# A five-layer decoder on two lanes: router logits straight in rows, epsilon inside the aggregation, another merge of the lanes

## The edit

The three routers lose the turn back: T itself is now the stationary operand, one 128x128 block for each sequence, and the weight's 4, 8 or 6 columns are moved over it, so the logits come out with tokens on the partitions. The copy on ScalarE and the second product on TensorE go away; the biases are laid out as rows and added by VectorE in the instruction that read the logits already. The statistics get a third group of (0, 0, 128 * epsilon), written once at the start, and the aggregation of the six layer norms reads 9 numbers instead of 6, so that its variance contains epsilon; the addition of line 936 goes away and GpSimd reads the variance itself. Each sequence's aggregation waits for its own statistics, and five empty instructions (`apart`) go away: three on TensorE ahead of the turns back, one on VectorE before the statistics and one between them and the aggregation. The strings of all engines are new: TensorE's has 79 letters where it had 66, and the first layer's dt product comes before the B and C product.

```
-            def gates(g, k, lhsT, step):
-                for b in range(GB):
-                    last = mm(bank[g][k][32 * b:32 * b + 32, 0:P], lhsT, T[g][:, b, :], start=True, stop=True)
+            def gates(g, k, weights, count, step):
+                for b in range(GB):
+                    last = mm(bank[g][k][:, b * count:(b + 1) * count], T[g][:, b, :], weights[:, 0:count],
+                              start=True, stop=True)
                 last.then_inc(sig(step, g), 1)
-            def gates_back(g, k, step):
-                tr(bank[g][k][:, 0:GATES], gT[g], ident[0:GATES, 0:GATES]).then_inc(sig(step, g), 1)
...
-                m_xt, m_dtt, m_bc, m_dt, *halves(m_xs, 0), *halves(m_xs, 1), m_gram, m_z, m_xhr,
+                m_xt, m_dt, m_bc, *halves(m_xs, 0), *halves(m_xs, 1), m_gram, m_z, m_xhr,
...
-                f_xt, f_gt, f_gate_rows, f_prob_t, f_spread, f_gather, f_rows,
+                f_xt, f_gates, f_prob_t, f_spread, f_gather, f_rows,
...
-                e_xt, e_gt, *halves(e_up, 0), e_gate_rows, *halves(e_up, 1), ...
+                e_xt, e_gates, *halves(e_up, 0), *halves(e_up, 1), ...
...
-            def moments(g, src, pre):
-                for b in range(GB):
-                    last = dve.bn_stats(st6[g][:, b, :], src[:, b, :])
-                last.then_inc(sig(f"{pre}_stats", g), 1)
-                dve.wait_ge(*at(g, f"{pre}_stats"))
-                apart(dve)
-                for b in range(GB):
-                    last = dve.bn_aggr(mv[g][:, b, :], st6[g][:, b, :])
+            def moments(g, src, pre, groups=6):
+                for b in range(GB):
+                    dve.bn_stats(st9[g][:, b, 0:6], src[:, b, :]).then_inc(sig(f"{pre}_stats{b}", g), 1)
+                for b in range(GB):
+                    dve.wait_ge(*at(g, f"{pre}_stats{b}"))
+                    last = dve.bn_aggr(mv[g][:, b, :], st9[g][:, b, 0:groups])
                 return last
...
-                    dve.tensor_scalar(sm[7][g][:, 0:GB], mv[g][:, :, 1], LN_EPS, None, ALU.add)\
-                        .then_inc(sig(f"n{n}_eps", g), 1)
...
-                dve.tensor_copy(lg, gate_rows(g, 3, NE1)).then_inc(sig("e_g_sb", g), 1)
+                dve.tensor_tensor(sm[0][g][:, 0:n], bank[g][3][:, 0:n], piece["bg"], ALU.add).then_inc(sig("e_g_sb", g), 1)
...
-                m_xt, move(gT_of, 3, "m_dtt_sb", "m_dtt", piece["dtb"][0:GATES], rows=GATES, cols=P),
-                move(tile_of(1), 0, "m_bc_sb", "m_bc"), m_dt_exp, ...
+                m_xt, move(tile_of(1), 0, "m_bc_sb", "m_bc"), m_dt_exp, ...
...
+                    pool.tensor_tensor(sm[6][g][:, 0:GB], mv[g][:, :, 1], neg_half[:], ALU.pow)\
+                        .then_inc(sig(f"n{n}_rstd", g), 1)
```

More of the change, by code:

```diff
@@ L49 @@
 STACK_BANKS = (1, 0, 2, 3)
-GATES = 32 * GB
 MASKED = -1e30
-N_CONSTANTS = 3
+N_CONSTANTS = 3 + 2 * 2
 N_DERIVED = 3
@@ L62 @@
                "own_col": NE0 * GB, "own_quarter": 4, "own_row": 2 * GB, "before": NE1 * NE1,
-               "normw": 1, "D2": NC, "convb": NC, "dtb": 1, "xbq0": 1, "xbk0": 1,
-               "xbq1": 1, "xbk1": 1, "bg": 1, "b1": NE1 * FT1},
+               "normw": 1, "D2": NC, "convb": NC, "dtb": GB * HS, "xbq0": 1, "xbk0": 1,
+               "xbq1": 1, "xbk1": 1, "bg": GB * NE1, "b1": NE1 * FT1},
     "mamba": {"dtT": 32, "inT": 4 * P, "bc": 2 * P},
@@ L79 @@
 SEQUENCES = {
-    "act": "m_xt_sb m_dtt_sb m_bc_sb m_dt_exp m_dt_ln m_u0 m_u1 m_tanh m_rd1 m_tz m_l0 m_l1 c_kt_sb "
+    "act": "m_xt_sb m_bc_sb m_dt_exp m_dt_ln m_u0 m_u1 m_tanh m_rd1 m_tz m_l0 m_l1 c_kt_sb "
            "x_k_sb x_k_h c_xt_sb c_q_sb c_exp0 c_exp1 c_ot_sb "
-           "f_xt_sb f_gt_sb f_gexp f_xi_sb1 f_act0 f_act1 f_act2 f_act3 f_y_sb0 f_y_sb1 f_add_sb "
+           "f_xt_sb f_gexp f_xi_sb1 f_act0 f_act1 f_act2 f_act3 f_y_sb0 f_y_sb1 f_add_sb "
            "l_xt_sb l_ek l_v l_eq l_at_sb x_xt_sb x_q_sb x_q_h x_qs1 x_qs0 x_qs2 x_qs3 x_sum x_at_sb "
-           "e_xt_sb e_gt_sb e_tanh",
-    "mamba_pe": "m_xt m_dtt m_bc m_dt m_xs0 m_xs1 m_gram m_z m_xhr m_seg0 m_seg1 c_kt x_k m_yb0 m_yb1 m_out",
-    "mamba_dve": "m_stats m_moments m_sq m_ms m_norm0 m_norm1 m_dt_sb m_dt_neg"
+           "e_xt_sb e_tanh",
+    "mamba_pe": "m_xt m_dt m_bc m_xs0 m_xs1 m_gram m_z m_xhr m_seg0 m_seg1 c_kt x_k m_yb0 m_yb1 m_out",
+    "mamba_dve": "m_stats0 m_stats1 m_moments m_sq m_ms m_norm0 m_norm1 m_dt_sb m_dt_neg"
                  " m_dt_one m_dt_den m_dt_rec"
@@ L89 @@
                  " m_skip0 m_skip1 m_gate",
-    "norm_dve": " ".join(f"n{n}_res n{n}_stats n{n}_mom n{n}_eps n{n}_row0 n{n}_row1" for n in range(6)),
+    "norm_dve": " ".join(f"n{n}_res n{n}_stats0 n{n}_stats1 n{n}_mom n{n}_row0 n{n}_row1" for n in range(6)),
     "pool": "m_rstd m_twice m_rd0 x_k_r1 x_k_m x_k_l n0_rstd c_mask c_resid n1_rstd f_scat n2_rstd l_resid "
@@ L94 @@
     "cross_dve": "c_max c_rsum c_pt_sb",
-    "choice_pe": "f_xt f_gt f_g f_pt f_bc f_xi f_rows f_up0 f_up1 f_t0 f_t1 f_up2 f_up3 f_t2 f_t3"
+    "choice_pe": "f_xt f_g f_pt f_bc f_xi f_rows f_up0 f_up1 f_t0 f_t1 f_up2 f_up3 f_t2 f_t3"
                  " f_down0 f_down1 f_add",
@@ L103 @@
     "heads_dve": "x_v_sb x_q_r1 x_q_m x_q_l x_nm_h x_nm_l x_rden x_att",
-    "mixture_pe": "e_xt e_gt e_g e_ct e_b2",
+    "mixture_pe": "e_xt e_g e_ct e_b2",
     "mixture_dve": "e_g_sb e_above e_equal e_tied e_rank1 e_rank e_sel e_half e_mean e_far e_comb e_ct_sb e_acc0",
@@ L113 @@
 READERS = {
-    "m_xt": (0, "m_xt_sb"), "m_dtt": (3, "m_dtt_sb"), "m_xs0": (1, "m_u0"), "m_dt": (3, "m_dt_sb"),
+    "m_xt": (0, "m_xt_sb"), "m_xs0": (1, "m_u0"), "m_dt": (3, "m_dt_sb"),
     "m_xs1": (2, "m_u1"), "m_bc": (0, "m_bc_sb"), "m_gram": (0, "m_gram_sb"), "m_z": (3, "m_sz"),
@@ L119 @@
     "c_ot": (1, "c_ot_sb"), "c_out": (0, "n1_res"),
-    "f_xt": (1, "f_xt_sb"), "f_gt": (0, "f_gt_sb"), "f_g": (1, "f_gsub"), "f_pt": (0, "f_pt_sb"),
+    "f_xt": (1, "f_xt_sb"), "f_g": (1, "f_gsub"), "f_pt": (0, "f_pt_sb"),
     "f_bc": (1, "f_onehot"), "f_xi": (2, "f_xi_sb1"), "f_rows": (3, "f_rows_sb"), "f_up0": (1, "f_act0"),
@@ L129 @@
     "x_rows": (0, "x_att"), "x_at": (1, "x_at_sb"), "x_out": (2, "n4_res"),
-    "e_xt": (1, "e_xt_sb"), "e_gt": (2, "e_gt_sb"), "e_g": (3, "e_g_sb"), "e_ct": (2, "e_ct_sb"),
+    "e_xt": (1, "e_xt_sb"), "e_g": (3, "e_g_sb"), "e_ct": (2, "e_ct_sb"),
     "e_b2": (2, "e_acc0"),
@@ L138 @@
 TURNS = {
-    "sp": "00110101",
+    "sp": "10010101",
     "pe":
-        "0bb000000010101111000000011011aaaa101010111010cc01cccccccc0cc0c0ccc1011cccc1cccc10100ggg000101001g00"
-        "01000000000010g101111111101100111111110111010ff0ffffff1hh1100hh10101ff100gg0g01110ff101101b1b1bb0100"
-        "01000ff0f1011010111ddddd01000100000100100000000000100010101111010111111111111111111111",
+        "00000100111001100011000011bb0111101100100dd01dd110dd01dddd01dd1dddddddddddddddd1dd01dd00100000h00000"
+        "00010011011110011001111101111111110d1ddd00d1d0101hhh0h101cccccc10010ggggg000110ee010fff0111a01bb1bbb"
+        "1bb01c0001000ff0ff10111011011ddd10dd100001000000010011111011111111101000001001001101010111111",
     "dve":
-        "0001010000010010100110111010010010101000100110011010010111010111100110111000011010011101011100010010"
-        "00011111111100001010010010000100110111111111",
+        "0010100010101000101100110110100110001001100101010011011000111100111110010111000011100101010110000010"
+        "00011111111100001011101011000010101101011101",
     "act":
-        "0000001010001001001111110101011000011110010110000101101101011011010100001111110000000001110111110100"
-        "0100001011111111",
-    "pool": "0011100001010010111100011100101101",
+        "0000010010101001111001110011001101011100000111010101110001110100000011111100000000011111011110100001"
+        "0111101011",
+    "pool": "0011001010000111110110011001010101",
 }
@@ L280, in decoder @@
         B16 = [A03[g][:, 0, 0:W // 2].bitcast(BF16) for g in range(LANES)]
-        gT = [HTW[g][0:GATES, 0, 0:P] for g in range(LANES)]
         cT = [HTW[g][0:NE1, 1, 0:W] for g in range(LANES)]
@@ L288, in decoder @@
         NMP = [lane(f"NMP{n}_", [NH, W], BF16) for n in range(2)]
-        st6, mv = lane("st6", [P, GB, 6]), lane("mv", [P, GB, 2])
+        st9, mv = lane("st9_", [P, GB, 9]), lane("mv", [P, GB, 2])
         sm = [lane(f"sm{n}_", [P, 64]) for n in range(8)]
@@ L315, in gate_rows @@
         def gate_rows(g, k, count):
-            return bank[g][k][:, 0:GATES].rearrange("p (b e) -> p b e", b=GB)[:, :, 0:count]
+            return bank[g][k][:, 0:GB * count].rearrange("p (b e) -> p b e", b=GB)
         def chosen(g, b):
@@ L454, in m_xt, with m_dt @@
                 to_c(g, 0, R[g], "m_xt", [f"m_norm{b}" for b in range(GB)])
-            def m_dtt(g):
+            def m_dt(g):
                 if g == 1:
@@ L459, in m_dtt @@
                 pe.wait_ge(*at(g, "m_xt_sb"))
-                gates(g, 3, piece["dtT"], "m_dtt")
+                gates(g, 3, piece["dtT"], HS, "m_dt")
             def m_xs(c, n):
@@ L474, in m_xs @@
```

(58 more changed lines are left out.)

## What the kernel has to compute

```
x = _layernorm(x + mamba(x))            # _rmsnorm, dt = softplus(dt_raw + dt_bias) for 4 heads
x = _layernorm(x + cross_attention(x, ctx))
x = _layernorm(x + expert_choice(x))    # scores = x @ gate_w, 8 experts; softmax; top_k over the tokens
x = _layernorm(x + linear_attention(x))
x = _layernorm(x + cross_attention_16_heads(x, ctx))
x = _layernorm(x + mixture(x))          # gate_logits = x @ Wg + bg, 6 experts; top 2 of them
_layernorm: (x - mean) * rsqrt(var + 1e-5) over the 128 channels
_rmsnorm:   x * rsqrt(mean(x * x) + 1e-6) * w
```

## The kernel as it stood

| | before |
|---|---|
| time, median of 3 runs (lowest to highest) | 164.14 us (163.83 to 164.57) |
| profiled execution: span of the slowest core (of all cores) | 161.2 us (159.3 to 161.2) |
| PE busy | 138.7 us (86%), 1212 matmuls |
| of them line 422, results that nobody reads | 19.1 us, 66 matmuls |
| DVE busy | 97.6 us (61%) |
| ACT busy | 73.3 us (46%) |
| POOL busy | 33.3 us (21%) |
| granted clock, median of the two dies | 0.991 and 0.994 |
| chain that ended last, by engine | PE 49%, issue 23%, DVE 16%, DMA 3%, POOL 3%, ACT 2% |

### Its profile

How to read it: one execution, slowest core, us unless ns; L and a number is a source line. 1 busy time by engine, 2 the same in 40 slices (tenths; PEclk the granted TensorE clock), 3 DMA queues, 4 the chain that set the end, 5 groups by cost and what they waited for, 6 DMA issues and landing times.

```text
span 161.2 us, 3209 instructions; the slowest of 8 cores (159.3 to 161.2 us)
## 1 busy us (share of the span) xinstructions
PE 138.7 (86%) x1212; PEld 94.0 (58%) x1212; DVE 97.6 (61%) x344; ACT 73.3 (46%) x163; POOL 33.3 (21%) x56
## 2 busy tenths in 40 slices
PE   0299999979977999889999988998899799999960
PEld 0248666636524555667568456666446378978850
DVE  1457067876768945874435768598922445757572
ACT  3035678946033069203362143535478756435400
POOL 0303523752440054001630150100000300101001
PEclk9999999999999999999999999999999999999997
DMA  5989999983430000000000000000000000000101
GB/s 77 319 161 329 307 350 312 354 285 99 118 98 0 4 0 0 6 0 0 6 0 4 0 0 0 0 4 0 4 8 4 2 0 0 4 0 0 33 0 33
DMA packets 5046, 11.77 MB, mean 73 GB/s; under 512 B 546, under 2 KB 3560, under 8 KB 4648
## 3 DMA queue, kind: packets, MB, share of 16 engines
q1 hardware_dynamic: 5032, 11.58, 23.8%
HBM read 10.49 MB, written 1.05 MB: 72 GB/s over the span
## 4 chain that ended last, share of the span: by engine, by line
PE 49%; issue 23%; DVE 16%; DMA 3%; POOL 3%; ACT 2%; SPq 0%; DVEq 0%; POOLq 0%; ACTq 0%
PE bank L859 5%; PE bank L469 5%; PE bank L632 5%; PE bank L878 3%; DMA w_mamba<-in_w_mamba 3%; PE bank L429 3%; POOL sm L1542 3%; PE bank L661 3%; PE bank L434 3%; PE bank L422 3%; PE bank L511 2%; DVE X L944 2%; PE bank L644 2%; DVE small L1144 2%; PE bank L440 2%
## 5 line engine op out<-in xcount | busy, mean ns | idle before, releaser
L1542 POOL TENSOR_TENSOR sm<-sm,neg_half 128x2 f32<-128x2 f32 x14 | 10.1, 724 | 104.8 <-DVE sm L936 93.9
L422 PE MATMUL bank<-w_shapes 128*128 128x512 bf16 x66 | 19.1, 389 | 0.0
L1509 ACT ACTIVATE HF<-bank,w_shapes 128x256 f32<-128x256 f32 x24 | 10.0, 470 | 8.5 <-PE bank L859 6.7
L859 PE MATMUL bank<-T,w_mixture 128*128 128x256 f32 x48 | 13.0, 390 | 0.0
L1360 ACT ACTIVATE A<-bank 128x256 f32<-128x256 f32 (+1 forms) x14 | 5.3, 381 | 16.4 <-PE bank L661 8.6
L878 PE MATMUL bank<-w_mixture,HF 128*128 128x128 f32 x96 | 12.4, 277 | 0.0
L878 PEld LDWEIGHTS bank<-w_mixture,HF 128*128 128x128 f32 x96 | 12.0, 191 | 0.5 <-issue 0.2
L916 DVE TENSOR_REDUCE sm<-bank 128x4 f32<-128x512 f32 (+2 forms) x20 | 11.1, 604 | 2.0 <-PE bank L444 1.1
L944 DVE TENSOR_SCALAR X<-R,mv,sm 128x128 f32<-128x128 f32 x24 | 8.0, 399 | 5.0 <-POOL sm L1542 5.0
L1360 ACT ACTIVATE T<-bank 128x256 f32<-128x256 f32 x10 | 3.8, 383 | 15.3 <-PE bank L429 15.3
L1177 DVE COPY HID<-bank 128x512 f32<-128x512 f32 x8 | 5.4, 681 | 8.1 <-PE bank L644 8.1
(11 more groups left out here) (224 smaller groups left out, 281.8 us busy)
## 6 DMA issues: line engine op xcount, KB each, us to landing
w_choice<-in_w_choice SPq DMA_DIRECT2D x1, 2064.0 KB, 14.9
w_choice_down<-in_w_choice_down SPq DMA_DIRECT2D x1, 2048.0 KB, 19.2
w_mixture<-in_w_mixture SPq DMA_DIRECT2D x1, 1552.0 KB, 24.7
KS<-k_parts SPq DMA_DIRECT2D x4, 192.0 KB, 3.2
w_select<-in_w_select SPq DMA_DIRECT2D x1, 672.0 KB, 21.0
w_conv<-in_w_conv SPq DMA_DIRECT2D x1, 512.0 KB, 6.3
k_parts<-KPART SPq DMA_DIRECT2D x4, 128.0 KB, 4.0
w_mamba<-in_w_mamba SPq DMA_DIRECT2D x1, 400.0 KB, 5.5
```

The lines of the kernel that those rows point to most:

```text
L422: mm(bank[g][k][:], dense[:, 0:P], dense, start=True, stop=True)
L859: last = mm(bank[g][e % 2][:, f * W:(f + 1) * W], we1[:, e, f * P:(f + 1) * P], flat(T[g]), start=True, stop=True)
L1509: act.activation(HFW[g][:, e % 4, f * W:(f + 1) * W], bank[g][e % 2][:, f * W:(f + 1) * W], ACT.Gelu, bias=piece["b1"][:, FT1 * e + f:FT1 ...
L1542: pool.tensor_tensor(sm[6][g][:, first:first + GB], sm[7][g][:, 0:GB], neg_half[:], ALU.pow)\
```

## Measured

The edit saved 2.9% of the run time.

The kernel takes 159.19 us (median of 4 runs, 158.65 to 160.11) where the kernel before takes 164.31 us; the ratio is 0.971, with an interval from 0.968 to 0.974. That is 5.1 us less, faster than the forecast of 162.0 us and outside its range.

The account below looks back on a forecast made before the run. Latency of small dependent steps around routers and norms was taken to set the time, TensorE bounding only parts. Terms 0.7 + 0.2 + 1.2 = 2.1 us took 164.14 to 162.0 us, range 160.4 to 163.8.

Parts of the forecast that it names:

- The expert choice's router: Round from first product to VectorE's read: 1.15 us becomes 0.45 us; both lanes need it, so 0.7 us less.
- The dt product: First layer's dt product loses the same kind of round, but the convolution beside it keeps TensorE busy: 0.2 us less.
- The mixture's router: Router in the mixture, running beside the up products: no gain, beyond a little work of TensorE.
- The norms: Six norms per lane lose the 0.27 us epsilon addition, at most 1.6 us, plus finer waits; partly covered, counted 1.2 us.
- The third group: Extra group in each norm's aggregation, 0.26 us for two before: should add a few hundredths each time.
- The new order as the way to a slower kernel: Unread matmuls or the other lane's step delay the chain in five or six places: 165.2 us; slower by over 0.5%: 0.07.

## Review

### Why the prediction was right or wrong

The two lanes are called A and B here. The direction was right, and so was its reason for the norms and for the expert choice's router: small dependent steps set the time there, and removing them shortens it. It was not the reason in the mixture, where the gain is TensorE's own time and the forecast had nothing. The size was wrong, 2.1 us forecast and 5.1 us measured.

**The main cause.** The shorter code makes the kernel faster, and not the new order of the lanes. With all of the new code in the old order the kernel took 160.13 us, beside 164.38 us for the kernel before, which is 4.25 of the 5.1 us; the new order with the old code took 165.19 us, 0.8 us more than before. In the old order the three new routers, with the four constants that the change writes at the start, are worth 2.5 us (161.84 us) and the norms 1.7 us; the new order adds the last 0.9 us (159.19 against 160.13 us, with ranges of times that overlap, but median spans of the eight cores of 154.6 to 156.0 us against 156.7 to 157.5 us).

**The expert choice's router: 0.7 us, forecast as one round of 1.15 us becoming 0.45 us.** The round became 0.62 us. The new products occupy TensorE for 0.60 us, and VectorE reads 0.02 us later; the forecast had 0.45 us for both. What reached the end was 0.45 us, from lane A's router; lane B's, which runs between lane A's up products, brought nothing that the trace shows. The mechanism was right, but the term of 0.7 us was too large by a quarter of a microsecond.

**The dt product: 0.2 us.** It lies ahead of the first norm, whose start moves with the arrival of the weights by more than that: in the kernel before it lies between 29.5 and 31.3 us on the eight cores. It stays open.

**The mixture's router: nothing, because it runs beside the up products.** This step was wrong. With only that router new the kernel took 162.98 us beside 163.85 us, and the trace shows 0.81 us less in the mixture. I had read "beside other work" as covered. But the products are TensorE's own work, and in the mixture TensorE issues one product after another without a gap. The turn back, its wait and its empty instruction cost 0.40 us in lane B's router (six up products took 1.70 us with it among them and 1.30 us without); by lane, the stretch became 0.32 us shorter at lane A's router and 0.49 us at lane B's.

**The norms: 0.27 us each, 1.2 us in sum.** The mechanism was right and the term too small. A norm lost 0.40 us, from 1.65 to 1.25 us between the residual addition and GpSimd's start: I counted 0.27 us for the addition of epsilon with its gaps, of which 0.07 us, the hand-over to GpSimd, stays; and I took the finer waits and the empty instructions, which are another 0.20 us, as next to nothing. What the other lane covers depends on the order. In the old order the norms gave 1.7 us, although one of VectorE's pauses (below) came back with them, and four of the 11 norms behind the first gave 0.07 us or less. In the new order putting the old norms back costs 3.2 us (162.42 against 159.19 us), 0.29 us for each of those 11, and none is covered. The third group is about as small as forecast, 13 ns for each aggregation (186 against 173 ns).

**The new order as the way to a slower kernel, 165.2 us.** With the old code the time came out so, 165.19 us, but not in that way, so the number was luck: nothing shows steps of the chain held up in five or six places, the part behind the first norm of lane A is 1.0 us shorter than in the kernel before, and the loss lies ahead of it, where lane A's first norm comes 2.9 us later. With the new code the order gains instead, 0.9 us where it cost 0.8 us. The norms are worth 1.7 us in the old order and 3.2 us in the new, which is most of this difference of 1.7 us: the new order leaves no norm covered, so it needs them short. It also brings the lanes' ends together. The last norms of the two lanes started 156.68 - 147.09 = 9.6 us apart before and 151.98 - 149.81 = 2.2 us apart after. What share of the 0.9 us hangs on that was not separated.

**What was not in the forecast at all.** The kernel before has two pauses of 0.46 us on VectorE that hang on a place in its stream of instructions. The change writes four constants at the start, which moves the later instructions. The same four instructions alone, read by nobody, made the kernel before 0.4 us faster (163.42 beside 163.85 us, ratio 0.992 to 0.999), 0.6 us in the trace (0.23 + 0.35). That accounts for a part of what the routers alone seem to give, since that kernel has the four instructions too: 0.45 us at the expert choice, 0.8 us in the mixture and 0.6 us of pauses are as much as the 1.86 us that the trace of that kernel shows. In the full change only one of the two pauses goes; in place of the other VectorE pauses for 0.31 us.

### What to carry to other kernels

Ask of a removed instruction on whose queue it stood. On an engine that issues without gaps, as TensorE in the mixture here, it was paid whatever ran beside it. And measure a hand-over from the start of the first step to the start of the next engine's: the waits and empty instructions between small steps were as long here as the step that was to be removed (0.20 and 0.20 us). Before a new order of the lanes is credited with a gain, run it with the old code and the old order with the new code: here it cost 0.8 us with the old code and gave 0.9 us with the new.

### What the runs showed of the hardware

VectorE can pause for 0.46 us, on every core, at an instruction that needs nothing from another engine, and four instructions added at the start of the kernel make one such pause vanish and leave 0.11 us of the other. The kernel with all new code in the old order has one of the two again, at the same kind of instruction:

```profile
66.78 0.08 DVE L1126 MATCH_VALUE_LOAD small<-topv,small 16x8 f32 x1 [0.46 <-DVE topv L1123]
```

The kernel after has a shorter one on every core, the timeline of VectorE on core 0; the second pair of rows is the same two steps without it:

```profile
63.80 0.08 DVE L1124 MATCH_VALUE_LOAD small<-topv,small 16x8 f32 x1
64.18 0.28 DVE L1124 MATCH_REPLACE8 small<-topv,small 16x128 f32<-16x128 f32 x1 [0.31 <-issue]
...
65.02 0.08 DVE L1124 MATCH_VALUE_LOAD small<-topv,small 16x8 f32 x1
65.10 0.26 DVE L1124 MATCH_REPLACE8 small<-topv,small 16x128 f32<-16x128 f32 x1
```

In both kernels the late instruction is the 188th in the trace's record of VectorE, as it is at the first pause of the kernel before; at the other pause of the kernel before it is the 316th. So a difference of half a microsecond between two versions can come from where their code lies.

The kernel after runs part of the first layer at a lower TensorE clock, on all eight cores, though it is the fastest. Busy time and granted clock by stretch (start and end in us, length, PE busy, PEclk, DMA share, GB/s), core 0:

```profile
15.00:20.00 5.00, 5.00 (x30) 1.00 1.04 326
20.00:25.00 5.00, 5.00 (x21) 0.90 0.94 341
25.00:30.00 5.00, 5.00 (x33) 0.81 1.00 332
30.00:35.00 5.00, 5.00 (x21) 0.81 0.85 293
```

The kernel in the same order with the norms put back, core 6:

```profile
20.00:25.00 5.00, 5.00 (x27) 1.00 0.97 299
25.00:30.00 5.00, 5.00 (x34) 1.00 0.92 341
```

A mean of 0.81 means that the clock was not at 2.4 GHz all of that time. TensorE had been busy without a gap before it fell (5.00 of 5.00 us), but so it was in the other kernel, whose clock stayed at 1.00. The first norm of lane A comes at 32.97 us there and at 32.01 us with the norms put back, although that kernel has more to do. I put this 1 us down to the clock, since nothing else in that stretch was changed for the worse; no run takes it by itself, and it is argued and not shown. What made the clock fall was not tried, and it isn't this kernel's alone: with only the mixture's router new one core ran at a mean of 0.979, the others at 0.989 to 0.999.
